# A load stream that starts with at most two units in flight, in a two-pass graph filter

## The diff under test

For units 2 to 5 SP now waits, ahead of the issue, until the last piece of the unit two places ahead has landed. Units 0 and 1 are issued as before, and the wait from unit 6 on is unchanged.

```diff
                 if u >= RAW:
                     sp.wait_ge(lo_ready, made(u - RAW))
+                elif u >= 2:
+                    sp.wait_ge(raw_loaded[u - 2][pieces(u - 2) - 1], 16)
                 for h in range(pieces(u)):
                     sp.dma_start(raw[:, u % RAW, cols(u, h)], source(u, h)).then_inc(raw_loaded[u % RAW][h], 16)
```

## The computation

```python
x_spec = jnp.einsum('nk,nc->kc', adj, x)
coefs  = jnp.exp(-evals * jnp.clip(t[0], 1e-08, None))[:, None]
out    = jnp.einsum('nk,kc->nc', adj, coefs * x_spec)
y      = _layernorm(x + out, axis=-1)          # eps 1e-5
```

## Baseline

| what | value |
|---|---|
| median of 3 runs | 373.31 us (373.18 to 373.43) |
| the profiled execution, its own time | 372.92 us |
| its span in the profile | 371.1 us |
| TensorE busy | 363.0 us, 98% |
| VectorE busy | 331.7 us, 89% |
| ScalarE busy | 271.6 us, 73% |
| loaded and stored by the DMA engines | 140.82 MB, mean 379 GB/s |
| chain that ended last | PE 78%, DMA 14%, DVE 3%, SPq 2% |
| 256 KB pieces of unit 0, issue to landing | 3.5 us |
| 512 KB pieces of units, issue to landing | 12.5 us |

### Its profile

How to read it: one execution, slowest core, us unless ns; L and a number is a source line. 1 busy time by engine, 2 the same in 40 slices (tenths; PEclk the granted TensorE clock), 3 DMA queues, 4 the chain that set the end, 5 groups by cost and what they waited for, 6 DMA issues and landing times.

```text
span 371.1 us, 4386 instructions
## 1 busy us (share of the span) xinstructions
PE 363.0 (98%) x1628; PEld 298.5 (80%) x1628; DVE 331.7 (89%) x319; ACT 271.6 (73%) x224; POOL 0.7 (0%) x6
## 2 busy tenths in 40 slices
PE   8899999999999999999999999999999999999995
PEld 6688788878888888888888888888888888888884
DVE  4899889799889987999989998999989999998984
ACT  5887777788687777898977786776776776776751
POOL 0000000000000000000000000000000000000000
PEclk9999999999999999999999999999999999999999
DMA  7999999999999999999999999999999999999800
GB/s 238 414 409 411 420 421 411 420 423 421 421 421 419 421 422 420 405 369 423 421 419 413 415 366 392 414 319 428 371 412 404 375 408 333 391 416 335 369 34 28
DMA packets 23781, 140.82 MB, mean 379 GB/s; under 512 B 2896, under 2 KB 3536, under 8 KB 8912
## 3 DMA queue, kind: packets, MB, share of 16 engines
q1 hardware_dynamic: 23616, 140.47, 94.6%
q10 hardware_dynamic: 144, 0.07, 0.1%
HBM read 138.43 MB, written 2.10 MB: 379 GB/s over the span
## 4 chain that ended last, share of the span: by engine, by line
PE 78%; DMA 14%; DVE 3%; SPq 2%; ACT 1%; issue 0%; ACTq 0%
PE ps_acc L586 25%; PE ps_acc L594 25%; PE ps_acc L583 25%; DMA raw<-in_a_wide 14%; DVE a_lo L358 2%; SPq L232 2%; PE ps_turn L537 2%; ACT a_hi L261 1%; PE ps_acc L544 1%; SPq L201 0%; DVE x_lo L350 0%; DVE stat L405 0%; DVE mean_var L451 0%; DVE sums L400 0%; ACT rows L312 0%
## 5 line engine op out<-in xcount | busy, mean ns | idle before, releaser
L358 DVE TENSOR_TENSOR a_lo<-raw,a_hi 128x2048 fp32r<-128x2048 f32 (+2 forms) x162 | 293.8, 1840 | 29.1 <-ACT a_hi L261 27.3
L261 ACT ACTIVATE a_hi<-raw 128x2048 fp32r<-128x2048 f32 (+2 forms) x162 | 250.2, 1559 | 71.8 <-PE ps_acc L586 40.7
L583 PE MATMUL ps_acc<-a_hi,x_hi 128*128 128x512 f32 x256 | 101.5, 396 | 2.6 <-ACT a_hi L261 2.6
L586 PE MATMUL ps_acc<-a_hi,x_lo 128*128 128x512 f32 x256 | 100.2, 392 | 0.1
L583 PE MATMUL ps_acc<-a_hi,y_hi 128*128 128x512 f32 x252 | 98.9, 392 | 0.0
L586 PE MATMUL ps_acc<-a_hi,y_lo 128*128 128x512 f32 x252 | 98.1, 389 | 0.0
L594 PE MATMUL ps_acc<-a_lo,x_hi 128*128 128x512 f32 x256 | 69.2, 390 | 0.0
L594 PE MATMUL ps_acc<-a_lo,y_hi 128*128 128x512 f32 x252 | 67.4, 389 | 0.0
L583 PEld LDWEIGHTS ps_acc<-a_hi,x_hi 128*128 128x128 f32 x256 | 48.3, 189 | 14.8 <-issue 3.8
L594 PEld LDWEIGHTS ps_acc<-a_lo,x_hi 128*128 128x128 f32 x256 | 47.8, 188 | 10.8 <-DVE a_lo L358 0.7
L586 PEld LDWEIGHTS ps_acc<-a_hi,x_lo 128*128 128x128 f32 x256 | 48.4, 189 | 10.0 <-DVE x_lo L350 0.4
(11 more groups left out here) (41 smaller groups left out, 43.3 us busy)
## 6 DMA issues: line engine op xcount, KB each, us to landing
raw<-in_a_rows SPq DMA_DIRECT2D x64, 1024.0 KB, 8.3
raw<-in_a_wide SPq DMA_DIRECT2D x36, 1024.0 KB, 12.1
raw<-in_a_cols SPq DMA_DIRECT2D x16, 1024.0 KB, 10.5
raw<-in_a_wide SPq DMA_DIRECT2D x22, 512.0 KB, 12.5
x_raw<-in_x_turned SPq DMA_DIRECT2D x4, 512.0 KB, 10.9
out<-rows SPq DMA_DIRECT2D x7, 256.0 KB, 7.1
raw<-in_a_wide SPq DMA_DIRECT2D x4, 256.0 KB, 3.5
x_raw<-in_x SPq DMA_DIRECT2D x2, 512.0 KB, 13.1
```

Of the source, the lines that this page charges most:

```text
L261: nc.scalar.activation(a_hi[:, u % SPLIT, span(u, h)], raw[:, u % RAW, span(u, h)], ACT.Copy)\
L358: nc.vector.tensor_tensor(a_lo[:, u % SPLIT, span(u, h)], raw[:, u % RAW, span(u, h)], a_hi[:, u % SPLIT, span(u, h)].bitcast(F32), ALU.su ...
L583: nc.tensor.matmul(acc, side_hi[:, tile], part, start=k == 0, stop=False)
L586: mm = nc.tensor.matmul(acc, side_lo[:, tile], part, start=False, stop=False)
```

## Forecast, written ahead of the run

The prediction took TensorE, busy for 98% of the span, to bound the kernel. The delayed issues summed to 0 and a possible gain counted 0.2 us, for a forecast of 373.1 us, range 371.9 to 375.0 us.

## On the chip

The kernel needs nearly the same time, 0.24% more.

The changed kernel takes 373.60 us (median of 22 runs, 372.46 to 375.32) against 372.59 us for the kernel before (22 runs, 372.18 to 373.43). The ratio is 1.0024, 95% interval 1.0016 to 1.0033: slower by 0.9 us, with an interval of 0.6 to 1.2 us (the bare medians differ by 1.0 us). The spread grew too: 2.9 us from the fastest to the slowest run, where it was 1.3 us. The profiled execution took 374.02 us, with a span of 372.2 us, so it lost somewhat more than the median.

A forecast was written before the change was run, and what follows sets the result against it.

The forecast's parts named there:

- TensorE has no reserve, and a delay before 22 us goes to the end: At the start, TensorE runs just behind the loads (2.73 us per unit against 2.56 us), so early load delays reach the end nearly in full.
- About 1.7 us from issue to landing without the transfer: For a load in the stream: 1.9 us from issue to landing for 64 KB, estimated as 1.7 us without its transfer.
- 0.7 us of slack remains and no gap opens: At units 2 to 5: a unit lands 4.4 us after the one two ahead, the stream needs 5.1 us; sum 0.
- The path to slower: At four units, drifting DMA engines run dry until the last lands, 0.5 us each, giving 375.3 us; slower had chance 0.22.
- The possible gain: In the early rate dip (241 and 255 GB/s), spreading issues returns up to 0.9 us; a quarter counted, 0.2 us.

## Afterwards

### Why the prediction was wrong

The prediction was no change (373.1 us, chance 0.50). Measured was a loss of 0.24% (interval 0.16 to 0.33%), 0.9 us. The time of 373.60 us lies in the stated range, partly by luck: the forecast started from 373.31 us, the median of three runs, and the kernel before gave 372.59 us over 22. The direction and the likeliest case were wrong.

**The main cause.** For units 3 to 5, waiting until the unit two places ahead has landed on all 16 DMA engines leaves the faster engines too little queued work. In the traced execution the load stream fell from 413 to 364 GB/s between 9 and 21 us, and TensorE, which has no reserve there, passed the delay to the end. With the waits at units 3 to 5 alone the kernel lost 0.23%, with the wait at unit 2 alone nothing (ratio 0.9996). Issuing only half a unit sooner, on the first half of the same unit, gave everything back (ratio 1.0001, 0.9992 to 1.0010). So the depth at units 3 to 5 is shown to be the cause by the runs. That it works through the engines' leads rests on the landings in the traces. No run varied the lead alone.

**TensorE has no reserve, and a delay before 22 us goes to the end: right.** In the traced execution the second half of unit 5 was rounded 0.90 us later, TensorE's wait at 42 us came 1.15 us later, and the last rows were written 1.08 us later.

**About 1.7 us from issue to landing without the transfer: right.** With one unit in flight it measured 1.8 us. The data itself began to move sooner, 1.07 us after the issue.

**The step that failed: "0.7 us of slack remains and no gap opens".** The slack was the time that the stream needs for two units, 5.1 us, less the 4.4 us from one landing to the landing two units on. This takes all 16 engines to finish a unit together. But the landing that SP waits for is that of the last engine. In the changed kernel's trace the middle engine had finished unit 1 1.46 us earlier (9.57 against 11.03 us). Its slack was therefore 0.7 - 1.5 = -0.8 us. From the second half of unit 1 to the first half of unit 3 that engine then took 4.54 us (9.57 to 14.11), where it had taken 3.82 us in the kernel before (9.83 to 13.65): 0.72 us lost, and by unit 5 it was 1.11 us behind the kernel before. The lead differs between executions. In this one the last engine also landed unit 0 at 8.02 us, so unit 2 was issued at 8.04 us, where the prediction had about 6.3; in the execution with the wait at unit 2 alone it was issued at 6.32 us. The landing records of the kernel before already showed a lead of 0.9 us (9.83 against 10.74), more than the slack. The Trainium skill, page "DMA: Bandwidth & Descriptors", section "Why a DMA increments its semaphore by 16 and not by 1", says that the engines of a DMA finish independently and that the semaphore counts them. These traces agree, with 0.3 to 2.3 us between the first engine's and the last one's landing of a piece.

**The path to slower was named rightly and priced too high.** It had engines that drift apart and run dry, 0.5 us at each of four units, 2.0 us in all and 375.3 us. Measured was 0.9 us. The wait at unit 2 cost nothing measurable: unit 1 and a 192 KB piece of x are still ahead of it, and in the trace with only that wait left the middle engine had unit 0 only 0.1 us before the last one. And the slowest engine, whose landing starts the next rounding, lost less than the others in the trace of the changed kernel: its distance to the middle one shrank from 1.46 us at unit 1 to 0.73 us at unit 5. The path had a chance of 0.22, which was too low for a margin that was smaller than one engine's lead. The queue also did not simply run dry: of the 1.4 us that the traced execution lost, 0.28 us was time with too few packets open, and 0.97 us lay in packets that took over 0.3 us in place of 0.16. What slows all of these is open.

**The possible gain, counted with 0.2 us, does not show.** The dip to about 250 GB/s near 6 us was to vanish if issues back to back or a deep queue caused it. SP now issued nothing between 4.4 and 8.0 us, and the rate still fell to 270 GB/s, for one slice in place of two. The middle engine had the second half of unit 1 0.26 us sooner (9.57 against 9.83), but the last engine had it at 11.03 us, where it was 10.74. With the wait at unit 2 alone, which spreads the issues in the same way, the kernel took 0.9996 of the time before (0.9985 to 1.0007), so a gain of 0.2 us is neither shown nor excluded. What causes the dip stays open.

**The loss against the depth.** One unit in flight cost 9.4 us, one and a half 3.5 (both with some microseconds of the lower TensorE clock in the trace), two 0.9, two and a half and three nothing measurable, with an interval of about 0.1% either way. The depth from which on the stream is whole lies between 2 and 2.5 MB for this load, which moves about 0.41 MB per us.

### What to carry to other kernels

A throttle that waits for a landing is priced on the engines that finish early, not on the landing. Behind the load that is waited for, the queue must hold work for what a load takes beyond its own transfer plus their lead over the slowest engine. As an estimate from these traces that is 1.8 + 1.5 = 3.3 us, at 0.41 MB per us about 1.4 MB, where the change leaves 1 MB and half a unit more leaves 1.5 MB. The lead is not a constant: at unit 1 it was 0.3 to 1.6 us in the eight traces, and the changed kernel's runs lie between 372.46 us, no loss at all, and 375.32 us. Where the margin of such a sum is smaller than the lead that the landing records already show, count the gap as likely. And where the consumer has no reserve, a loss in the first 20 us of the stream is a loss at the end.

### What the runs showed of the hardware

- A queue that is short of work does not show as idle. In the changed kernel the DMA share between 9 and 21 us is 1.00 against 1.03, while the rate is 12% lower; 28 packets of 4 KB took over 0.4 us between 8 and 24 us and none in the kernel before. In that stretch they occur in number only in the kernels with two units in flight or fewer. Why such a packet is slow was not tried. Some began near 16.2 us, 2.7 us after the latest issue of a unit, and 11 took as long in the dip near 6 us of the kernel before, so a wait for the next unit's data does not explain them all.
- One engine can be far behind the rest at the start: the fourth piece of unit 0 landed on the last engine at 8.02 us in the profiled execution, 1.9 us after the middle one. On the way a single 2 KB packet took 1.77 us, from 5.34 to 7.11 us, where 0.08 us is usual. In the kernel before the piece landed at 6.33 us. A wait on a landing makes such an event hold up SP.
